# Last layer norm of a gated two-layer kernel: row mixing on PE, square roots on ScalarE, second-layer expert sums shared out

### What is the reference?

```python
x = x + tanh(g_xattn[0]) * xattn0(layernorm(x), ctx_512, ...)
x = x + tanh(g_ffn[0])   * ffn0(layernorm(x), ...)        # top 2 of 8 experts, gelu
x = x + tanh(g_xattn[1]) * xattn1(layernorm(x), ctx_512, ...)

def ffn1(tgt, Wr, br, W1, b1, W2, b2, gamma, beta):
    top_v, top_i = top_k(tgt @ Wr.T + br, 2)
    top_w = softmax(top_v)
    o = relu(tgt @ W1.T + b1) @ W2.T + b2                 # of each expert
    tgt2 = sum over the two chosen experts of top_w * o
    return layer_norm(tgt + tgt2) * gamma + beta          # eps = 1e-5
x = x + tanh(g_ffn[1]) * ffn1(layernorm(x), ...)
```

### Which lines change?

In the last stage GpSimd makes, during the second layer's expert tiles, a diagonal matrix of each column of weights (32 of 128x128, in the space of `v_s`). PE then sums in PSUM: identity x normalised row, plus two diagonals x expert rows; 14 unread products and the first seven identity products stand in the wait for the loads. DVE reads the statistics from PSUM, ACT takes square roots (its table is loaded ahead), DVE reciprocals, ACT scales from PSUM. DVE adds the even batches and GpSimd the odd ones; there are six groups for five.

In the second layer's attention ACT scales the first expert row of batches 4 to 15 and GpSimd adds it; DVE adds the second one. In both layers the normalised rows of six of the eight pairs of batches are made by ACT (ahead of the exponentials) instead of GpSimd, which makes their shift with two small operations; and PE makes the softmax weights' sums (`weights`) ahead of the next batch's query product.

```diff
-L_GROUPS = ((0, 2), (2, 6), (6, 10), (10, 14), (14, 16))
+L_GROUPS = ((0, 2), (2, 5), (5, 8), (8, 11), (11, 14), (14, 16))
+SPREAD = 12
-L_ADDS = (2, 5, 7, 10, 13, 14, 15)
...
+        spread = v_s[:, :, :, :].rearrange("p b c d -> p (b c) d")[:, 0:2 * B, :]
...
@@ GpSimd, attention
                     rsqrt(S["rs2"], b, frs[:, :, 1], frs[:, :, 0], fmv[:, :, 1], mhalf[:, 0:2])
+                    S["rs2"].wait(pool, b, 2)
+                    pool.tensor_tensor(frs[:, :, 2], fmv[:, :, 0], frs[:, :, 1], ALU.mult).then_inc(S["rs2"].sem, 1)
+                    S["rs2"].wait(pool, b, 3)
+                    pool.tensor_scalar(frs[:, :, 3], frs[:, :, 2], -1.0, None, ALU.mult).then_inc(S["rs2"].sem, 1)
...
-                    if live_pair(b4) and b4.c < B - 3:
-                        S["rs2"].wait(pool, b4)
-                        for j in range(2):
-                            pool.tensor_scalar(xfa[:, b4.c - 1 + j, 0:D], x[:, seq(b4.back(1 - j))], fmv[:, j, 0:1],
-                                               frs[:, j, 1:2], ALU.subtract, ALU.mult).then_inc(S["f2"].sem, 1)
...
+                    if l == 1 and UN <= s.c + 3 < B:
+                        n = Step(s.c + 3)
+                        pool.wait_ge(s_scaled, n.c - UN + 1)
+                        pool.tensor_tensor(x[:, seq(n)], ob[n.slot(UN)][:, 0, :], x[:, seq(n)], ALU.add)\
+                            .then_inc(s_first, 1)
@@ GpSimd, experts of the second layer
+            def spread_weight(n):
+                pool.tensor_scalar(spread[:, n, :], ident[:, :], w01[:, n:n + 1], None, ALU.mult).then_inc(l_spread, 1)
...
+                def tile_and_spread(t):
+                    tile(t)
+                    if SPREAD + t.c < 2 * B:
+                        spread_weight(SPREAD + t.c)
+                if l == 1:
+                    hear(pool, "spread")
+                    for n in range(SPREAD):
+                        spread_weight(n)
+                pipeline(pool, NT, UN, 0, tile if l == 0 else tile_and_spread)
@@ GpSimd, last stage (the power -0.5 of each group is gone)
+            hear(pool, "late")
+            for b in range(B):
                 pool.wait_ge(l_nrm, b + 1)
                 pool.tensor_tensor(nrm[:, b, :], nrm[:, b, :], gam[:, :], ALU.mult).then_inc(l_gam, 1)
-                if b not in L_ADDS:
+                if b % 2:
                     pool.wait_ge(l_gam, b + 1)
+                    pool.wait_ge(l_bet, 1)
+                    pool.tensor_tensor(res[:, b, :], nrm[:, b, :], x[:, b * D:(b + 1) * D], ALU.add).then_inc(l_odd, 1)
@@ PE, attention
                         values(b3, bank[6])
+                    if live(b3):
+                        weights(b3)
                     if live(b1):
                         S["c1"].wait(pe, b1)
                         mm(bank[5][:, NC * T:NC * T + P], wq[l][:, :], xnT[:, :]).then_inc(S["q"].sem, 1)
-                    if live(b3):
-                        weights(b3)
@@ PE, last stage
+            layers[1]["oc"].wait(pe, Step(NT - 1))
+            for b in range(7):
+                mm(bank[b][:, 0:D], ident[:, :], xfa[:, b, 0:D], True, False)
+            unread(bank[7][:, :], 14)
+            pe.wait_ge(l_spread, 2 * B)
+            for b in range(B):
+                o = bank[b % 8][:, 0:D]
+                if b >= 8:
+                    pe.wait_ge(l_nrm, b - 7)
+                if b >= 7:
+                    mm(o, ident[:, :], xfa[:, b, 0:D], True, False)
+                pe.wait_ge(l_row[[b < hi for lo, hi in L_LOADS].index(True)], 32)
+                mm(o, spread[:, 2 * b, :], obx[:, 0, b, :], False, False)
+                mm(o, spread[:, 2 * b + 1, :], obx[:, 1, b, :], False, True).then_inc(l_mix, 1)
@@ ACT, attention: at the start of a step, and between the copy of mxs and the exponentials
+                    if l == 1 and UN <= s.c + 3 < B:
+                        n = Step(s.c + 3)
+                        s_ob.wait(act, n)
+                        rows0 = ob[n.slot(UN)][:, 0, :]
+                        act.activation(rows0, rows0, ACT.Identity, scale=w01g[:, 2 * n.c:2 * n.c + 1],
+                                       bias=zero_row[:, 0:1]).then_inc(s_scaled, 1)
...
+                        if live_pair(b4) and b4.c < B - 3:
+                            S["rs2"].wait(act, b4)
+                            for j in range(2):
+                                act.activation(xfa[:, b4.c - 1 + j, 0:D], x[:, seq(b4.back(1 - j))], ACT.Identity,
+                                               scale=frs[:, j, 1:2], bias=frs[:, j, 3:4]).then_inc(S["f2"].sem, 1)
@@ ACT, last stage
+            act.activation(preload[:, 2:3], zero_row[:, 0:1], ACT.Sqrt)
+            hear(act, "consts")
             for n, (lo, hi) in enumerate(L_GROUPS):
+                act.wait_ge(l_mv, hi)
+                act.activation(lrs[:, 0, lo:hi], lmv[:, lo:hi, 1], ACT.Sqrt, bias=eps_col[:, 0:1]).then_inc(l_rs, 1)
                 act.wait_ge(l_nq, n + 1)
                 for b in range(lo, hi):
-                    act.activation(nrm[:, b, :], mix[:, b, :], ACT.Identity, scale=lrs[:, 1, b:b + 1],
+                    act.activation(nrm[:, b, :], bank[b % 8][:, 0:D], ACT.Identity, scale=lrs[:, 1, b:b + 1],
                                    bias=lrs[:, 3, b:b + 1]).then_inc(l_nrm, 1)
@@ DVE, attention of the second layer
-                        s_ob.wait(dve, n)
-                        for k in range(2):
...
+                        if n.c < UN:
+                            s_ob.wait(dve, n)
+                            dve.scalar_tensor_tensor(x[:, seq(n)], ob[n.slot(UN)][:, 0, :], w01g[:, 2 * n.c:2 * n.c + 1],
+                                                     x[:, seq(n)], ALU.mult, ALU.add).then_inc(cm.sem, 1)
+                            cm.wait(dve, n, 1)
+                        else:
+                            dve.wait_ge(s_first, n.c - UN + 1)
+                        dve.scalar_tensor_tensor(x[:, seq(n)], ob[n.slot(UN)][:, 1, :], w01g[:, 2 * n.c + 1:2 * n.c + 2],
+                                                 x[:, seq(n)], ALU.mult, ALU.add).then_inc(cm.sem, 1 if n.c < UN else 2)
@@ DVE, experts: gate_weights at the second layer's first tile instead of its seventh
-                    if s.c == 6:
+                    if s.c == (6, 0)[l]:
                         gate_weights(l)
@@ DVE, last stage
-                dve.wait_ge(l_rs, 2 * n + 2)
+                dve.wait_ge(l_rs, n + 1)
+                dve.reciprocal(lrs[:, 1, lo:hi], lrs[:, 0, lo:hi]).then_inc(l_rec, 1)
+                dve.wait_ge(l_rec, n + 1)
                 dve.scalar_tensor_tensor(lrs[:, 3, lo:hi], lmv[:, lo:hi, 0], -1.0, lrs[:, 1, lo:hi],
                                          ALU.mult, ALU.mult).then_inc(l_nq, 1)
...
             for b in range(B + 1):
                 if b < B:
-                    dve.wait_ge(l_row[[b < hi for lo, hi in L_LOADS].index(True)], 32)
-                    dve.scalar_tensor_tensor(mix[:, b, :], obx[:, 0, b, :], w01[:, 2 * b:2 * b + 1],
-                                             xfa[:, b, 0:D], ALU.mult, ALU.add).then_inc(l_sum, 1)
+                    dve.wait_ge(l_mix, b + 1)
+                    if b >= 2:
+                        dve.wait_ge(l_mv, b - 1)
+                    dve.bn_stats(lst[:, b % 2, :], bank[b % 8][:, 0:D]).then_inc(l_sum, 1)
                 if b >= 1:
-                    dve.wait_ge(l_sum, 3 * b)
+                    dve.wait_ge(l_sum, b)
                     dve.bn_aggr(lmv[:, b - 1, :], lst[:, (b - 1) % 2, :]).then_inc(l_mv, 1)
-                if b < B:
...
-                    dve.scalar_tensor_tensor(mix[:, b, :], obx[:, 1, b, :], w01[:, 2 * b + 1:2 * b + 2],
-                                             mix[:, b, :], ALU.mult, ALU.add).then_inc(l_sum, 1)
...
-                    dve.bn_stats(lst[:, b % 2, :], mix[:, b, :]).then_inc(l_sum, 1)
                 for n, (lo, hi) in enumerate(L_GROUPS):
-                    if b == min(hi + 1, B):
+                    if b == hi + 1:
                         shift(n)
-                for c in L_ADDS:
...
+                        if n >= 2:
+                            adds(n - 2)
+            shift(len(L_GROUPS) - 1)
+            for n in range(len(L_GROUPS) - 3, len(L_GROUPS)):
+                adds(n)
```

More of the change, by code:

```diff
@@ L170, in build @@
         fmv = sb("fmv", [P, 2, 2])
-        frs = sb("frs", [P, 2, 2])
+        frs = sb("frs", [P, 2, 4])
         xfT = sb("xfT", [P, 2 * T])
@@ L214, in build @@
         obx = wb1[:, :].rearrange("p (k b d) -> p k b d", k=2, b=B)
-        mix = wa1[:, 0:B * D].rearrange("p (b d) -> p b d", b=B)
+        spread = v_s[:, :, :, :].rearrange("p b c d -> p (b c) d")[:, 0:2 * B, :]
         nrm = wa1[:, B * D:2 * B * D].rearrange("p (b d) -> p b d", b=B)
@@ L242, in build @@
         first_row = sb("first_row", [P, NT])
-        preload = sb("preload", [P, 2])
+        preload = sb("preload", [P, 3])
+        eps_col = sb("eps_col", [P, 1])
         lt8 = sb("lt8", [P, E, E])
```

(57 more changed lines are left out.)

### Where does the old version spend its time?

One profiled execution on the slowest core, in us unless ns is written; L12 is line 12 of the kernel. 1 busy time (PEld: TensorE's weight loads), 2 busy tenths in 40 slices (PEclk: granted clock), 3 DMA queues, 4 the chain that ended last, 5 costly groups with the idle time before them and its releaser, 6 DMA issues.

```text
span 460.1 us, 15686 instructions
## 1 busy us (share of the span) xinstructions
PE 387.5 (84%) x5368; PEld 308.5 (67%) x5371; DVE 326.1 (71%) x1164; ACT 214.7 (47%) x609; POOL 229.6 (50%) x369
## 2 busy tenths in 40 slices
PE   8999999996899899999599989997679999997000
PEld 4566666664578899997266666665559999996000
DVE  4668999986668566665558999987555666666592
ACT  3645555544544344442245555553446666664022
POOL 7313377767605344453203357776733445445176
PEclk9589999999599899999769999999899999999555
DMA  6969000011112122221200010001211222221612
GB/s 176 326 167 285 3 28 27 29 33 43 46 50 74 43 72 76 75 67 49 70 24 26 26 38 27 28 33 51 72 55 50 72 68 73 71 70 42 189 34 57
DMA packets 38690, 32.73 MB, mean 71 GB/s; under 512 B 6984, under 2 KB 32245, under 8 KB 38613
## 3 DMA queue, kind: packets, MB, share of 16 engines
q1 hardware_dynamic: 34069, 22.12, 17.6%
q0 software_dynamic: 4544, 9.61, 6.7%
HBM read 20.50 MB, written 11.21 MB: 69 GB/s over the span
## 4 chain that ended last, share of the span: by engine, by line
PE 50%; DVE 17%; POOL 14%; issue 11%; DMA 5%; ACT 1%; DVEq 0%; ACTq 0%; SPq 0%; POOLq 0%
PE banks L710 46%; POOL xg_rows L585 7%; PE banks L713 4%; DVE mx L1355 4%; DMA o_rows<-room,ids 3%; DVE room L1422 2%; DVE x L1339 2%; POOL wa L687 1%; POOL frs L577 1%; DVE mxp L1364 1%; DVE stats L1322 1%; DVE wa L1661 1%; DVE wa L1654 1%; POOL xfa L615 1%; DVE lst L1664 1%
## 5 line engine op out<-in xcount | busy, mean ns | idle before, releaser
L665 POOL DMA_INDIRECT o_rows<-room,ids x78 | 76.0, 975 | 98.1 <-DVE room L1596 46.5
L710 PE MATMUL banks<-room 128*128 128x128 f32 x624 | 85.4, 281 | 3.3 <-DVE room L1573 2.5
L710 PE MATMUL banks<-wa,room 128*128 x624 | 83.6, 277 | 0.1
L710 PEld LDWEIGHTS banks<-room 128*128 128x128 f32 x624 | 77.9, 196 | 5.3 <-issue 5.1
L585 POOL DMA_INDIRECT xg_rows<-xfa,slots x64 | 64.6, 1009 | 26.5 <-issue 18.4
L710 PEld LDWEIGHTS banks<-wa,room 128*128 128x128 f32 x624 | 76.9, 193 | 0.4 <-issue 0.2
L1121 ACT ACTIVATE room<-banks 128x384 f32<-128x384 f32 x128 | 52.4, 497 | 28.4 <-PE banks L710 28.4
L1355 DVE TENSOR_REDUCE mx<-banks 128x8 f32<-128x648 f32 x64 | 50.1, 825 | 13.1 <-PE banks L710 12.7
L1216 ACT ACTIVATE room<-banks,b_cols 128x128 f32<-128x128 f32 x156 | 44.6, 368 | 26.6 <-PE banks L710 26.6
L1573 DVE COPY room<-wa 128x512 f32 x78 | 33.1, 426 | 28.7 <-issue 19.1
L1076 ACT ACTIVATE room<-banks 128x128 f32<-128x128 f32 (+1 forms) x110 | 31.1, 282 | 47.4 <-PE banks L713 47.4
(11 more groups left out here) (191 smaller groups left out, 657.6 us busy)
## 6 DMA issues: line engine op xcount, KB each, us to landing
room<-xg_rows SPq DMA_DIRECT2D x78, 68.5 KB, 1.8
wa<-in_L_ffn_w SPq DMA_DIRECT2D x1, 2048.0 KB, 10.7
wb<-in_L_ffn_W SPq DMA_DIRECT2D x1, 2048.0 KB, 16.8
ob<-o_rows SPq DMA_DIRECT2D x32, 64.0 KB, 1.9
wb<-o_rows SPq DMA_DIRECT2D x6, 256.0 KB, 4.4
o_rows<-room,ids POOLq DMA_INDIRECT x78
x<-in_x SPq DMA_DIRECT2D x4, 256.0 KB, 4.0
xg_rows<-xfa,slots POOLq DMA_INDIRECT x64
```

The source lines that it names most:

```text
L665: pool.indirect_dma_start(out=o_dram[l], in_=o_sb[t.slot(UN)][:, :], in_offset=None, out_offset=bass.IndirectOffsetOnAxis(ap=ids[t.slot(UN ...
L710: return pe.matmul(out_, lhsT, rhs, start=start, stop=stop)
```

### How long did it take before?

| what | value |
|---|---|
| median of 3 runs | 460.9 us |
| the profiled execution's own time | 461.97 us |
| its span in the profile | 460.1 us |
| mean granted PE clock | 0.91 of full speed |
| busy: PE, DVE, POOL, ACT | 387.5, 326.1, 229.6, 214.7 us |
| chain that ended last: PE, DVE, POOL, issue, DMA | 50%, 17%, 14%, 11%, 5% |
| last expert tile's product on PE ends | 422.3 us |
| the last stage's first row load is issued | 427.19 us |

### What happened to the run time?

The edit saved 1.4% of the run time.

The changed kernel took 454.64 us (median of 4 runs, 453.23 to 457.05), against 462.54 us for the kernel before on the same chip (median of 4): a ratio of 0.9856, 95% interval 0.982 to 0.9893. It is faster, by 6.7 us of 462.5 by the ratio (7.9 by the medians), and that lies within 2%.

The account below looks back on a forecast made before the run. DVE was taken to bound the stretch behind the last expert tile; moving its two sums to PE closes the span near 450 us, 10 us less, while attention changes roughly cancel. Forecast 451 us, range 446.5 to 455.5.

Parts of the forecast that it names:

- The last stage's sum: Last stage: without both sums DVE needs about 0.5 us a batch, last shift near 444.4, span closes near 450, 10 us less.
- PE's share: Last stage: PE's work on the sums stays below DVE's time even at the stretch's granted clock of 0.50.
- In the attention stages the changes roughly cancel: Both layers' attention: perhaps 2 us gained in the second, against 0.4 us lost in each of six first-layer steps.
- the credit of 2 us: Second layer's attention: DVE loses one 0.35 us sum in twelve steps, perhaps 2 us on the path.
- the 2.4 us charged: First layer's attention: ACT's scalings and the query product behind 0.86 us of weights cost 0.4 us in each of six steps.
- the likeliest case: Whole kernel: faster by over 2%, chance 0.58; within 2% had 0.37, slower by over 2% 0.05.
- The strongest way to the other side: Attention: scalings delay exponentials 0.96 us in all twelve steps, diagonal matrices hold back scatters; kernel takes 463 us.

### Why was the prediction right about the last stage and wrong about the total?

**The main cause of the outcome** is the last stage: with that part of the change alone the kernel took 452.13 us against 461.58 us (ratio 0.9783, 0.9736 to 0.9831). DVE had two weighted sums of 0.35 us for each of 16 batches in front of everything else; PE, which stood idle, does them now. The stage fell from 32.9 to 23.8 us in the whole change's trace, to 23.4 us with this part alone. How much of it the sums give is not shown by a run: the same part took the power -0.5 off GpSimd, 5.9 us of its work in the stage, and GpSimd, nearly without a gap in the second half (9.70 us busy of 10.36), is what paces the new stage. So the rows suggest that both moves were needed; none was run alone.

**The last stage's sum held, in part by luck.** The prediction said that DVE, rid of the two sums, still bounds with 0.5 us a batch, that the last shift comes at 444.4 us and the span closes 10 us earlier. Counted from the first row load's issue, that is 17.2 us to the last shift and 22.8 us to the end; measured were 17.1 and 23.8 us. But DVE is not the bound: from its first statistics to the last shift it was busy 8.98 us of 13.87. It waits for PE in the first batches, up to 0.7 us a batch, and GpSimd's chain of 24 operations paces the second half and ends the stage. That this chain takes as long as the sum made for DVE is luck. PE's share did not lengthen the stage, as was said: with its first products at half clock, once with the unread products and once without them, the stage took 23.6 and 23.5 us.

**"In the attention stages the changes roughly cancel" is the step that failed.** All attention edits together, with the last stage as before, made the kernel 2.4 us slower (1.0052, 1.0025 to 1.0079), which takes a quarter of the last stage's gain. The prediction had charged six steps of the first layer 0.4 us each, 2.4 us, for ACT's scalings and PE's new product order, and had credited 2 us for the sums that leave DVE in the second layer. Neither is what happened:

- The row scalings on ACT were expected to delay the exponentials. They fit into the gap of 0.82 us: they end at 99.92 us and the exponentials start at 99.97 us, and eleven steps of the first layer took 59.84 us in the whole change's trace, 60.30 before.
- Rows on ACT and shared sums, without the new product order, gave 460.81 us against 461.38 us (0.9987, 0.9953 to 1.0022). So of the credit of 2 us 0.6 us was left, within noise of nothing. In that kernel's trace the second layer's steps gain 1.0 us, and 0.7 us more pass from the last residual addition to the first expert tile's result, where two more small GpSimd operations stand in front of the last scatters.
- The order of two products on PE was priced only as a delay of ACT's work in the steps. Alone in the kernel before it cost 2.4 us (463.74 against 461.38 us; 1.0051, 1.0012 to 1.0089), and the whole change without it was 1.85 us faster in the medians, with overlapping intervals. Its cost equals the 2.4 us charged only by chance, for it does not arise as told: ten steady steps took 54.61 us with it and 54.83 without. Its runs spent 4.7 us more at PE's lower clock (standard error 2.2), those with all attention edits 5.0 us more, those with rows and sums alone 0.7 us more; by the spread within each kernel 4.7 us account for 0.9 to 1.5 us. Why the order should lower the clock was not found, and whether the rest is more than chance between runs stays open.

**The total.** Last stage (-10.0 us) and attention (+2.4 us) add up to -7.6 us, by the ratios of the kernels that had one part each; the whole change measured -6.7 us (interval -8.3 to -4.9). The forecast of 451 us, a change of 9.9 us from 460.9, took 10 us for the first term and nearly nothing for the second, which measured 2.4. The time of 454.64 us is inside the range of 446.5 to 455.5, near its upper end, and the likeliest case, faster by over 2%, did not come true.

**The strongest way to the other side** had the scalings delay the exponentials by 0.96 us and the diagonal matrices hold back the scatters. The exponentials were not delayed. The matrices held back the first scatter, but not the stage. The first twelve took 0.63 us each and the first scatter started only when they were done, 1.2 us after its tile was ready, in the GpSimd's timeline of the whole change:

```profile
345.38 7.55 POOL L665 TENSOR_SCALAR v_s<-ident,w 128x128 f32<-128x128 f32 x12 [3.55 <-DVEq L289]
353.10 1.03 POOL L674 DMA_INDIRECT o_rows<-room,ids  x1 [0.16 <-issue]
```

From the first to the last of the 39 tiles that layer then took 74.79 us; with the last stage's part alone, which has the same matrices, it took 73.86 us, and in kernels without them 73.75 us (before) and 74.73 us (the product order alone). The matrices cost nothing that stands out of that spread of single traces.

### What carries over to other kernels?

Where a stage has an idle engine and a chain of small vector operations, count what each batch costs on the loaded engine, and move the linear part: a scaled sum of rows is a product with a diagonal matrix, and the stage's gain could be forecast within a microsecond from the rows of before. Then count the other engines' chains in the stage too: here GpSimd's, not DVE's, set the new pace, and the forecast's size was right although its bound was not. Put each part of a composite change on the chip by itself: here the parts that looked free or helpful were worth nothing or cost a quarter of the gain, and one trace of before and one of after gave a suspect, a stretch at half clock, that stood elsewhere in other traces with and without the edit. An edit that only reorders an engine's work needs a run of its own; the rows of the steady steps do not show its price.

### What did the runs show of the hardware?

- PE sometimes stands still for 0.9 to 2.0 us with no releaser in the profile. Five of eight traces have such a pause between 35 and 49 us, and in each the granted clock fell to 1.2 GHz within 1.7 us of its end and stayed there for 3.4 to 13.7 us. (A pause of 1.42 us at 22 us, in the whole change's trace, was not followed by a fall.) In two of the five the expert weight loads filled the DMA engines during the pause (share 1.05); in the other three the share was 0.20 to 0.30, so full DMA engines are not a condition of it. All three traces with the new product order have such a pause, and two of the five without it; its cause was not found. This is the kernel with the last stage's part alone (old attention), PE's timeline and windows, the first of which is the pause:

```profile
45.07 0.94 PE L713 MATMUL banks<-room,kz 32*128 32x128 f32 x20
47.08 0.38 PE L713 MATMUL banks<-room,kz 32*128 32x128 f32 x2 [1.07 <-issue]
```

```profile
46.01:47.08 1.07, 0.01 (x1) 0.01 (x1) 0.96 (x5) 0.00 (x0) 0.00 (x0) 1.00 0.30 48
45.00:50.00 5.00, 3.93 (x62) 2.71 (x66) 3.15 (x15) 2.31 (x7) 1.57 (x5) 0.75 0.24 36
50.00:55.00 5.00, 5.00 (x68) 3.06 (x68) 2.25 (x6) 0.89 (x4) 0.09 (x1) 0.57 0.00 0
```

- The three traces without such a pause had a stretch at half clock earlier, between 12 and 27 us. So two traces can differ by several microseconds in a stretch that no edit touched: with the last stage's part alone, its attention as before, the time from the first residual addition to the sixth was 31.98 us, in the kernel before 27.37 us, while its first addition came 3.0 us earlier (24.94 us for 27.98). The 7.6 us that the whole change's trace lost in three steps are of this kind too: that execution is only 2.4 us above the median of its kernel. The place of the low stretch must be compared before a difference in such a stretch is put down to the change.
- Four runs of one kernel spread over 1.6 to 6 us, twelve over 6 to 8 us, and the time goes with the mean granted clock (correlation -0.72 over eleven runs of the kernel with PE's order alone, its slowest left out).
